# Two gathers moved ahead of a wait, a table load in four pieces, and x written to PSUM ahead of SBUF, in a recommendation tower on eight cores

### Which function is being tuned?

```python
e = stack([tbl_f[ids[:, f]] for f in range(32)], axis=1)      # (1024, 32, 16)
x0, xk, outs = e, e, []
for W in (W0, W1, W2):                                       # (32, 32, 64), (32, 64, 64), (32, 64, 64)
    xk = relu(einsum('bmd,bhd,mhk->bkd', x0, xk, W))          # three layers
    outs.append(sum(xk, axis=2))
z = concatenate(outs, axis=1)                                # (1024, 192)
h = concatenate([z, dense_ctx], axis=1)
h = maximum(h @ W_top1 + b_top1, 0)
h = maximum(h @ W_top2 + b_top2, 0)
y = h @ W_top3                                               # (1024, 1)
```

### What does the change do?

The first burst of gathers, ahead of the wait for the look-ups, has six gathers in place of four; seven follow the wait in place of nine, five of them under the second semaphore and two under the third. The small tables are loaded by four DMAs, as the second of three is cut into two. The zero matmuls ahead of the picks are 12, before 16. `after` writes x to PSUM first, straight from the accumulator, and x_pool behind it, in the stages (2,0), (2,1), (2,2) and (1,3) too; before, these wrote x_pool first and copied it to PSUM in one instruction.

```diff
-WARM = (7, 16, 8)
-BURSTS = (4, 11, 13)
+WARM = (7, 12, 8)
+BURSTS = (6, 11, 13)
...
-TABLE_PARTS = ((0, 4), (4, 9), (13, 6))
+TABLE_PARTS = ((0, 4), (4, 4), (8, 5), (13, 6))
...
-X_FIRST = (1, 0), (2, 3)
+X_FIRST = (1, 0), (2, 0), (2, 1), (2, 2), (1, 3), (2, 3)
```

### What does the profiler show before the change?

One profiled execution on the slowest core, in us unless ns is written; L12 is line 12 of the kernel. 1 busy time (PEld: TensorE's weight loads), 2 busy tenths in 40 slices (PEclk: granted clock), 3 DMA queues, 4 the chain that ended last, 5 costly groups with the idle time before them and its releaser, 6 DMA issues.

```text
span 119.3 us, 1930 instructions; the slowest of 8 cores (116.6 to 119.3 us)
## 1 busy us (share of the span) xinstructions
PE 100.6 (84%) x749; PEld 59.1 (50%) x749; DVE 85.4 (72%) x115; ACT 37.0 (31%) x85; POOL 62.9 (53%) x57
## 2 busy tenths in 40 slices
PE   5948900059999999979999989999987999999993
PEld 2738900013334346536556536556534566567691
DVE  1686993006385899099999699999699999993120
ACT  0120000002475983694100692110690005600132
POOL 0750077760000595199973199983199496595000
PEclk9996898555999999999999999999999999999999
DMA  3995971000759999999999899999700000000000
GB/s 42 219 253 81 281 190 8 6 6 19 181 151 202 323 291 327 341 268 328 319 335 287 242 323 335 315 214 198 141 27 0 0 5 0 0 0 0 5 0 0
DMA packets 6891, 18.68 MB, mean 157 GB/s; under 512 B 2161, under 2 KB 3154, under 8 KB 5730
## 3 DMA queue, kind: packets, MB, share of 16 engines
q1 hardware_dynamic: 4914, 18.14, 54.5%
q10 hardware_dynamic: 1552, 0.31, 1.5%
q0 software_dynamic: 416, 0.11, 1.2%
HBM read 17.97 MB, written 0.59 MB: 156 GB/s over the span
## 4 chain that ended last, share of the span: by engine, by line
PE 50%; DVE 13%; POOL 10%; ACT 9%; DMA 8%; issue 8%; SPq 1%; DVEq 0%; POOLq 0%
PE acc L580 31%; DVE prod L381 11%; DMA spread<-small 6%; ACT x_pool L491 5%; PE bank L628 5%; POOL prod_pool L321 5%; POOL spread L329 5%; PE acc L574 3%; PE bank L622 2%; DMA spread<-table,ids_sb 2%; DVE z L390 2%; PE bank L574 2%; PE bank L616 2%; PE acc L680 2%; ACT bank L501 2%
## 5 line engine op out<-in xcount | busy, mean ns | idle before, releaser
L381 DVE TENSOR_TENSOR prod<-spread,bank 128x1024 f32<-128x1024 f32 (+1 forms) x66 | 61.0, 994 | 8.9 <-ACT bank L501 5.9
L321 POOL TENSOR_TENSOR prod_pool<-spread,x_pool 128x512 f32<-128x512 f32 x40 | 50.2, 1279 | 32.6 <-ACT x_pool L491 29.2
L580 PE MATMUL acc<-prod,w 128*64 128x256 f32 x416 | 55.2, 385 | 3.1 <-DVE prod L381 2.8
L580 PEld LDWEIGHTS acc<-prod,w 128*64 128x64 f32 x416 | 27.7, 136 | 23.9 <-DVE prod L381 6.6
L580 PE MATMUL acc<-prod_pool,w 128*64 128x256 f32 x160 | 24.3, 382 | 0.2 <-POOL prod_pool L321 0.2
L329 POOL DMA_INDIRECT spread<-table,ids_sb x13 | 12.5, 960 | 13.2 <-PE bank L574 7.4
L628 PE MATMUL bank<-zeros 128*128 128x512 bf16 x23 | 9.2, 582 | 11.5 <-DMA spread<-table,ids_sb 10.3
L491 ACT ACTIVATE x_pool<-acc 64x256 f32<-64x256 f32 x32 | 12.1, 379 | 16.8 <-PE acc L580 16.5
L580 PEld LDWEIGHTS acc<-prod_pool,w 128*64 128x64 f32 x160 | 11.1, 137 | 6.5 <-POOL prod_pool L321 1.0
L628 PEld LDWEIGHTS bank<-zeros 128*128 128x128 bf16 x23 | 3.0, 136 | 16.6 <-DMA spread<-table,ids_sb 10.5
L504 ACT ACTIVATE relu_out<-acc 128x256 f32<-128x256 f32 x12 | 4.6, 384 | 18.3 <-PE acc L580 18.1
(11 more groups left out here) (48 smaller groups left out, 50.7 us busy)
## 6 DMA issues: line engine op xcount, KB each, us to landing
spread<-x_scratch SPq DMA_DIRECT2D x9, 1024.0 KB, 18.6
spread<-x_scratch SPq DMA_DIRECT2D x6, 512.0 KB, 12.2
w<-w SPq DMA_DIRECT2D x2, 512.0 KB, 5.7
first<-x_scratch SPq DMA_DIRECT2D x3, 256.0 KB, 17.8
w_top<-wt SPq DMA_DIRECT2D x2, 384.0 KB, 20.2
spread<-small SPq DMA_DIRECT2D x1, 576.0 KB
x_scratch<-xt SPq DMA_DIRECT2D x3, 192.0 KB, 2.6
w_top<-wt SPq DMA_DIRECT2D x1, 512.0 KB, 22.8
```

Source lines behind the costliest of these rows:

```text
L321: nc.gpsimd.tensor_tensor(prod_pool[:, k % POOL_SLOTS, :], tiles(u, t, 1)[:, 0, :], x_pool[layer - 1, u][:, :], ALU.mult).then_inc(pool_re ...
L381: nc.vector.tensor_tensor(prod[:, at * N:(at + count) * N].rearrange("p (t n) -> p t n", n=N), tiles(u, t, count), other.rearrange("p (a n ...
L580: last = nc.tensor.matmul(to[K * blk:K * blk + K, :], w, moving[:, blk * H:(blk + 1) * H], start=start, stop=stop)
```

### How long did it take before?

| | |
|---|---|
| median of 3 runs | 120.52 us (119.65 to 121.28) |
| the profiled execution, its own time | 121.12 us |
| its span on the slowest core (116.6 to 119.3 us over the cores) | 119.3 us |
| TensorE matmul busy | 100.6 us, 84% |
| VectorE busy | 85.4 us, 72% |
| GpSimd busy | 62.9 us, 53% |
| ScalarE busy | 37.0 us, 31% |
| chain that ended last | PE 50%, DVE 13%, POOL 10%, ACT 9%, DMA 8%, issue 8% |

### What did the forecast say?

In front, layer 1 waits until all thirteen gathers have landed and been transposed; at stage ends VectorE waits for ScalarE's writes. 120.5 - 4.9 (front) - 1.7 (write order) = 113.9 us, stated as 114.2, range 111.8 to 117.0.

### Did it help?

Faster: a run takes 4.5% less time than it did.

The changed kernel takes 115.45 us (median of four executions), the kernel before, measured beside it, 120.56 us; the ratio is 0.9554, 95% interval 0.9455 to 0.9653. In some executions of either kernel a few cores show a lower granted clock and the time is some per cent longer, as in one of these four (122.75 us); the ratios leave such executions out. The profiled execution took 115.38 us, with spans of 111.9 to 113.6 us over the cores; before, they were 116.6 to 119.3 us. Core 2 is the slowest in both profiled executions, so its two traces are compared here.

The account below looks back on a forecast made before the run.

Parts of the forecast that it names:

- 4.9 and 1.7 us: Forecast gains: 4.9 us in front, ahead of layer 1, and 1.7 us at stage ends from writing PSUM first.
- The gathers: Ahead of layer 1: two of nine gathers behind the wait move into GpSimd's idle time, 2 x 1.25 = 2.5 us off.
- The tables: Look-ups in front: with the middle piece cut in two, half run ahead; 1.5 us of the 16 matmuls' 3.49 saved.
- The zero matmuls: Ahead of the picks: sixteen end 1.0 us after the rows are ready; twelve end just then, 0.9 us more gained.
- The order of the writes: Three stage ends: VectorE starts about 0.7 us sooner, 2.1 us, less 0.4 us for TensorE's in-order products: 1.7 us.
- The new order in (1,3): Stage (1,3): nothing counted, as x comes no sooner, since ScalarE is longer on the stage before.
- The strongest rival: GpSimd, 1.3 us late at four stage ends, stalls TensorE; last table over 4 us late; about 124 us; slower: chance 0.02.

### Why the prediction held, and where its terms were off

The change made the kernel 4.5% faster (ratio 0.9554, medians 115.45 and 120.56 us), and most of that was won ahead of layer 1. On the slowest core 5.73 us were gained between start and store: 4.48 us up to the first pick, and 1.25 us in the stages behind. The forecast of 114.2 us (111.8 to 117.0) held; it had counted 4.9 and 1.7 us.

**The gathers: right.** The prediction took 2 x 1.25 us off, since GpSimd had sat idle for 7.35 us ahead of the look-ups' end and its row of gathers ended last ahead of the transpose. The stretch from the first gather behind the wait to the transpose fell from 12.56 to 9.95 us, and with two gathers put back alone it was 12.52 us again and the kernel took 117.5 us. This is the main cause: 2.6 of the 5.73 us.

**The tables: the size near, half of the reason missed.** The prediction expected 1.5 us because half of the look-ups could run ahead of the last piece. The look-ups ended 2.0 us sooner in the median of the eight cores, and 1.14 us sooner on the slowest. What the prediction left out is TensorE's clock: it took 3.49 us for the 16 matmuls behind the wait as work. In the kernel before, TensorE was idle for 2.05 us in the middle of the look-ups on core 2; its granted clock then read 0.67 and 0.50 in the next two windows of 2 us, and 16 matmuls took 3.49 us. On core 4 of the same execution the clock stayed at 1.00 over a wait of 1.37 us, and they took 2.02 us:

```profile
core 2: us, PE busy (x) PEld busy (x) DVE busy (x) ACT busy (x) POOL busy (x), PEclk, DMA share, GB/s
9.00:11.00 2.00, 1.61 (x9) 1.64 (x10) 1.03 (x3) 0.00 (x0) 0.00 (x0) 0.67 0.51 77
11.00:13.00 2.00, 2.00 (x11) 2.00 (x11) 1.97 (x3) 0.00 (x0) 0.00 (x0) 0.50 0.72 172
```

```profile
core 4: us, PE busy (x) PEld busy (x) DVE busy (x) ACT busy (x) POOL busy (x), PEclk, DMA share, GB/s
9.00:11.00 2.00, 1.90 (x18) 1.74 (x17) 0.46 (x2) 0.00 (x0) 0.00 (x0) 1.00 0.46 72
11.00:13.00 2.00, 1.87 (x12) 1.62 (x12) 1.97 (x3) 0.00 (x0) 0.00 (x0) 1.00 0.49 133
```

Five of the eight cores were at the low clock before, one after. With three pieces, otherwise as changed, and eight zero matmuls in the wait, all eight cores stayed at 1.00 and the kernel took 115.49 us, and GpSimd resumed at 13.98 us on the latest core; with three pieces and an empty wait it took 116.7 and 117.3 us, six cores fell, and the latest core resumed at 15.30. The Trainium skill, "TensorE: Matmul & The Clock Gate", Part 1, section "What's actually happening", says that the array's default is the lower of two rates (1.2 and 2.4 GHz) and that activity releases it; the run with the zeros agrees, with 2.02 us for the 16 matmuls on core 7 against 3.44 us on core 7 of the run without them. In the median of the cores the zeros gave back 1.0 of the 1.9 us that three pieces cost, which leaves 0.9 us to the work that runs ahead; the runs were on different chips.

On the slowest core, core 2, the clock is little of the gain, as it was low both times. It is the one core that read 0.50 after the change (the line is of the same view as the two above):

```profile
9.00:11.00 2.00, 2.00 (x12) 2.00 (x11) 1.91 (x3) 0.00 (x0) 1.24 (x2) 0.50 0.74 128
```

There the wait of 2.05 us is gone, but TensorE waited 1.89 us ahead of its first look-up, which began at 7.36 us in place of 6.18, and its 38 look-up matmuls took 0.3 us less from the first to the last, the wait not counted: 1.14 us in all. The timeline names VectorE for the wait of 1.89 us, but the one result of VectorE that the first look-up needs was there at 5.42 us, and the only other thing it waits for is the first piece of the tables, which so came late; whether the four pieces made it late is not shown, as over all profiled executions the first look-up began at 5.8 to 7.4 us with three pieces and at 5.6 to 7.8 us with four. That 1.5 us came near is thus in part luck. In the profiled executions of the five kernels with four pieces 3 of 40 cores were below 0.7 between 9 and 11 us, each behind a wait of 1.7 to 1.9 us ahead of its first look-up; with three pieces and an empty wait, 11 of 16.

**The zero matmuls: right in kind, oversized.** The prediction took 0.9 us off for four fewer. On the slowest core the stretch from transpose to first pick fell by 0.73 us. The prediction measured the 1.0 us from the end of the zeros, 31.26 us, to the rows, 30.20; but the first pick started at 31.09 before, and after the change it starts 0.15 us behind the rows (26.46 to 26.61), so there was less to gain. With 16 put back alone it rose by 0.3 us in the mean of the cores, and the kernel took 115.8 us. How long 16 take depends on the core: 4.96 to 6.14 us in that run.

**The order of the writes: the term was mis-sized, 1.24 us in place of 1.7.** The prediction gave VectorE 0.7 us at each of three stage ends and took 0.4 us in all for TensorE's wait on GpSimd. VectorE did start 0.73 us sooner each time. At the ends of (2,0) and (2,1), 0.48 us of it was paid back within the stretch that followed, 0.96 us in place of the 0.4, so that each gained 0.25 us. Behind (2,2) all 0.74 us stayed; TensorE idled 0.96 us for GpSimd there too, but a second wait of the kernel before, 0.64 us for VectorE, was gone. With the old order put back alone, the way from the end of (2,0) to the end of (2,3) was 50.86 us, with the new order 49.63. What was missed is that TensorE, once GpSimd's late first product has let it go, has 13.2 us of matmuls without a gap ahead of it: there it is the engine that sets the end, and 0.95 us that it idles at the start is not made up. With GpSimd's products taken a step later the two stretches fell from 17.66 to 17.43 us, which shows the wait at work, though it moved a part of it to other products and the stretch behind (2,2) lost 0.28 us. The new order in (1,3), which the prediction set at nothing, was not run by itself.

**The strongest rival**, GpSimd stalling TensorE at four stage ends and a late last table, did not come: the stall was there, 0.95 us at three stage ends, but it cost less than VectorE's earlier start gave, so that each stretch still came out 0.25 us or more shorter; and SyncE's next load behind the last table was issued at 10.2 to 11.2 us, before the change at 10.3 to 10.9.

### What carries over to other kernels?

An engine that waits idle ahead of a barrier is the place to put work that needs nothing of the barrier; count how many issues fit into the idle time, and the gain is their spacing, one for one, as long as the same row ends last. A short wait in the middle of TensorE's work can cost more than its own length, by the clock that it leaves behind (here up to 1.5 us in 16 matmuls), so compare the granted clock of all cores before calling a gap cheap. When a result is needed by two engines, serving one of them first is worth its lead only until the order of the common consumer makes it wait for the other.

### What was not expected of the hardware?

In the kernel before, one execution had cores at a granted clock of 1.00 and at 0.50 to 0.67 in the same 2 us, behind waits of 1.4 to 1.7 us on the former (cores 3, 4 and 5) and 1.3 to 2.1 us on the latter: the length of the wait alone does not tell which core falls. The clock is worth 1.5 us in 16 matmuls (3.49 against 2.02 us), and the slowest core sets the time. Four writes of 64 x 256 by ScalarE took 1.46 us into PSUM and 1.55 us into SBUF.
